# A three-layer cross network on one core: the first chunk's operands selected on TensorE, and two tables of kinds and the third weights' split rearranged

### What does this kernel compute?

```python
x0 = inputs                                   # (512, 39, 16), float32
xk = inputs
direct = []
for idx, (W, b) in enumerate(params):         # w0 (39,39,128), w1 and w2 (39,64,128)
    z = jnp.einsum('bhd,bkd,hks->bsd', x0, xk, W) + b[None, :, None]
    z = jax.nn.relu(z)
    if idx != n_layers - 1:
        half = z.shape[1] // 2
        xk = z[:, :half, :]
        direct.append(z[:, half:, :])
    else:
        direct.append(z)
logit = jnp.sum(jnp.concatenate(direct, axis=1), axis=-1)
```

### What does the change do?

The expanded operands of chunk 0 and of the two early couples of chunk 1 are no longer loaded. Instead the 39 plain fields of both chunks (`x_both`) and matrices of zeros and ones (`picks`) are loaded, and TensorE writes each couple's right-hand operand to PSUM by multiplying with such a matrix (`pick`): exactly in float32 for the first couple, and for the four others in one fast pass over the rounded fields (rows 0 to 38) and their remainders (rows 64 to 102) together. VectorE reads these operands from PSUM. ScalarE rounds the fields and the matrices; the remainder of x of chunk 0 is taken by VectorE, that of chunk 1 by GpSimd. GpSimd also takes over the second of the two sums of w0's halves, and waits for the last pick before it goes on. The left-hand operands are still loaded. In one go, ahead of the middle layer's eviction of chunk 0, ScalarE rounds all of w2, and GpSimd takes all its remainders ahead of its first couple of layer 2, where both were done piece by piece between couples. The tables of kinds of chunks 0 and 1 change for layers 1 and 2: the number of E couples goes from 7 and 7 to 7 and 5 in chunk 0, and from 3 and 1 to 4 and 0 in chunk 1. The order of the DMA issues at the start changes accordingly.

```diff
...
 KINDS_LAST = ("SDER", "SDSSSSSDES", "DSESESDSSD")
-KINDS_FIRST = ("EEEE", "EEEESEESED", "EESEESEEES")
+KINDS_FIRST = ("EEEE", "EEEESSEEED", "EESEESSSES")
 EARLY = 2
-KINDS_SECOND = ("EEER", "SDESSESDES", "SSDSESSSDS")
+KINDS_SECOND = ("EEER", "SSEEEDSSES", "DSSSDSSDSS")
 assert KINDS_SECOND[0].startswith(E * EARLY)
...
 REST_RAW = (2, 3)
+PICKED = TILES0 - 1
+PICK_ROWS = 64 + FIELDS
+PICKS = PICKED // 2 + EARLY
 REST_QUAD = 0
...
 def segments():
-    yield 0, 0, range(COUPLES[0])
+    for k in range(COUPLES[0]):
+        yield 0, 0, range(k, k + 1)
     yield 0, 1, range(EARLY)
...
-        early = spread[:, 3:5, :, :].rearrange("p q t c -> p (q t) c")[:, 0:1 + 2 * EARLY, :]
+        picking = spread[0:PICK_ROWS, SPREAD_RING - 1, :, :].rearrange("p t c -> p (t c)")
+        picks_raw = picking[:, 0:PICKED * 128].rearrange("p (t r) -> p t r", r=128)
+        x_raw = picking[:, PICKED * 128:PICKED * 128 + 2 * COLS].rearrange("p (a c) -> p a c", c=COLS)
         exact = sb("exact", [128, EXACT_RING, 2, COLS])
...
         lo = sb("lo", [128, LO_RING, 2, COLS], fp32r)
+        picks_rounded = lo[0:PICK_ROWS, 0, :, :].rearrange("p t c -> p (t c)")[:, 0:PICKED * 128].rearrange(
+            "p (t r) -> p t r", r=128)
+        x_split = lo[0:PICK_ROWS, 1, :, :]
+        early_left = raw[:, 1, 1, :]
         direct = sb("direct", [128, 2, COLS])
...
-        z = [pb(f"z{n}", [128, COLS]) for n in range(3)]
-        maps1 = pb("maps1", [128, COLS])
-        maps2 = pb("maps2", [128, COLS])
-        copies = pb("copies", [128, COLS])
+        z0_bank = pb("z0", [128, COLS])
+        z2_bank = pb("z2", [128, COLS])
+        z1_copies = pb("z1_copies", [128, 2, COLS])
+        maps = pb("maps", [128, 2, COLS])
         d_raw = pb("d_raw", [128, 2, COLS])
+        z = [z0_bank, z1_copies[:, 0, :], z2_bank]
+        copies = z1_copies[:, 1, :]
+        maps1, maps2 = maps[:, 0, :], maps[:, 1, :]
+        picked_pairs = [pair[:, :, :] for pair in (d_raw, maps, z1_copies, d_raw, z1_copies)]
...
+            load_x(0)
             load_fields(0, 0)
+            sp.dma_start(picks_raw[:, 2:, :], picks[:, 2:, :]).then_inc(picks_loaded[1], 16)
             sp.dma_start(w0_staged[:, W0_CUTS[1]:, :, :], w0[:, W0_CUTS[1]:, :, :]).then_inc(w0_loaded[1], 16)
-            load_fields(0, 1)
-            load_fields(0, 2)
+            load_x(1)
+            sp.dma_start(early_left, x_fields[1, :, 0, :]).then_inc(early_left_loaded, 16)
             sp.dma_start(w_exact[0][0:ROWS_REST, TILES0 - 1, :], w0_rest).then_inc(w0_rest_loaded, 16)
-            load_early(0)
-            load_early(1)
             for q in range(QUADS):
...
                     sp.dma_start(rest_fields, x_rest).then_inc(rest_fields_loaded, 16)
+            wait_multiplied(sp, 0, 0, COUPLES[0] - 1)
             load_fields(1, 0)
...
                         ahead = c == 1 and k < EARLY
-                        if ahead:
-                            dve.wait_ge(early_loaded[k], 16)
+                        if c == 0 or ahead:
+                            if ahead:
+                                dve.wait_ge(early_left_loaded, 16)
+                            elif k == 0:
+                                dve.wait_ge(fields_loaded[0], 16)
+                            if not rest and (c, k) != (0, 0):
+                                dve.wait_ge(picked, (k if c == 0 else COUPLES[0] - 1 + k) + 1)
                         elif k < 3:
-                            dve.wait_ge(fields_loaded[k], (c if c and k == 1 else c + 1) * 16)
-                        by = early[:, 0, :] if ahead else copies if c else field_copies
+                            dve.wait_ge(fields_loaded[k], (c - 1 if k == 1 else c if k == 2 else c + 1) * 16)
+                        by = early_left if ahead else copies if c else field_copies
                         first = 0 if rest else 1 + 2 * k
-                        by_field = (early if ahead else fields)[0:rows, first:first + tiles, :]
+                        by_field = fields[0:rows, first:first + tiles, :]
+                        if (c == 0 or ahead) and not rest:
+                            by_field = picked_pairs[k if c == 0 else COUPLES[0] - 1 + k]
                     else:
...
                         products, ready = d_raw[0:rows, 0:tiles, :], d_raw_ready
+                    if (layer, c, k) == (0, 0, 0):
+                        dve.wait_ge(first_picked, 1)
+                        nc.vector.tensor_tensor(products[:, 0, :], by_field[:, 0, :], by, ALU.mult).then_inc(
+                            first_multiplied, 1)
+                        dve.wait_ge(picked, 1)
+                        nc.vector.tensor_tensor(products[:, 1, :], by_field[:, 1, :], by, ALU.mult).then_inc(ready, 1)
+                        continue
                     nc.vector.tensor_tensor(products, by_field,
...
-            def sum_weights0(p):
-                a, e = W0_CUTS[p:p + 2]
-                dve.wait_ge(w0_loaded[p], 16)
+            def sum_weights0_first():
+                a, e = W0_CUTS[0:2]
+                dve.wait_ge(w0_loaded[0], 16)
                 nc.vector.tensor_tensor(w_exact[0][:, a:e, :], w0_staged[:, a:e, 0, :], w0_staged[:, a:e, 1, :],
-                                        ALU.add).then_inc(w0_summed, 1)
+                                        ALU.add).then_inc(w0_summed[0], 1)
+            def split_x0_lo():
+                dve.wait_ge(x_hi_ready, 1)
+                nc.vector.tensor_tensor(x_split[64:PICK_ROWS, 0, :], x_raw[64:PICK_ROWS, 0, :],
+                                        x_split[64:PICK_ROWS, 0, :].bitcast(fp32),
+                                        ALU.subtract).then_inc(x_lo_ready, 1)
             def multiply_rest():
...
             nc.vector.memset(rest_tile[:, :].bitcast(fp32), 0.0).then_inc(rest_cleared, 1)
-            for p in range(W0_PARTS):
-                sum_weights0(p)
-                multiply(0, 0, range(p, p + 1))
-            multiply(0, 0, range(W0_PARTS, COUPLES[0]))
+            split_x0_lo()
+            sum_weights0_first()
+            multiply(0, 0, range(COUPLES[0]))
             multiply(0, 1, range(EARLY))
...
+            def split_x1_lo():
+                pool.wait_ge(x_hi_ready, 2)
+                nc.gpsimd.tensor_tensor(x_split[64:PICK_ROWS, 1, :], x_raw[64:PICK_ROWS, 1, :],
+                                        x_split[64:PICK_ROWS, 1, :].bitcast(fp32),
+                                        ALU.subtract).then_inc(x_lo_ready, 1)
+            def sum_weights0_second():
+                a, e = W0_CUTS[1:3]
+                pool.wait_ge(w0_loaded[1], 16)
+                nc.gpsimd.tensor_tensor(w_exact[0][:, a:e, :], w0_staged[:, a:e, 0, :], w0_staged[:, a:e, 1, :],
+                                        ALU.add).then_inc(w0_summed[1], 1)
+            sum_weights0_second()
+            pool.wait_ge(w0_summed[1], 1)
+            pool.wait_ge(x_lo_ready, 1)
+            split_x1_lo()
+            pool.wait_ge(picked, PICKS)
             weights_split_lo(1, 4 * REST_AT)
...
                     weights0_split_lo()
-                    split[0] = 1
-                if (layer, c) == (2, 0):
-                    weights_split_lo(2, 2 * min(k + WEIGHTS_AHEAD, KEPT if k < KEPT else COUPLES[2]))
-                elif (layer, c) in ((0, 2), (2, 1)):
                     weights_split_lo(2, TILES)
-                if split[1:] == [len(RUNS[1]), len(RUNS[2])]:
                     weights_last_split_lo(2)
                     pool.wait_ge(weights_last_lo[2], 1)
-                    split[1] += 1
+                    split[0] = 1
                 split_lo(layer, c, k)
...
         def _(pe):
+            def pick(n):
+                c, k = divmod(n, COUPLES[0] - 1)
+                for t in range(2):
+                    if n == 0:
+                        mm = nc.tensor.matmul(picked_pairs[n][:, t, :], picks_raw[0:FIELDS, t, :], x_raw[0:FIELDS, 0, :],
+                                              start=True, stop=True)
+                        if t == 0:
+                            mm.then_inc(first_picked, 1)
+                    else:
+                        mm = nc.tensor.matmul(picked_pairs[n][:, t, :], picks_rounded[:, 2 * k + t, :],
+                                              x_split[:, c, :], start=True, stop=True)
+                mm.then_inc(picked, 1)
             def contract(layer, c, couples):
...
                     for p, (w, part, rows) in enumerate(passes):
+                        if (layer, c, k, p) == (0, 0, 0, 1):
+                            pe.wait_ge(picks_ready, 1)
+                            pe.wait_ge(x_lo_ready, 1)
+                            pick(1)
+                            pe.wait_ge(exact_ready, 1)
                         mm = nc.tensor.matmul(z_of(layer, c)[:, :], w[0:rows, :], part[0:rows, :],
...
                 nc.tensor.matmul(z[2][:, :], final[:, 0:OUT], final[:, :], start=True, stop=True)
-            contract(0, 0, range(COUPLES[0]))
```

(74 more changed lines are left out.)

### What did one profiled run look like?

One profiled execution on the slowest core, in us unless ns is written; L12 is line 12 of the kernel. 1 busy time (PEld: TensorE's weight loads), 2 busy tenths in 40 slices (PEclk: granted clock), 3 DMA queues, 4 the chain that ended last, 5 costly groups with the idle time before them and its releaser, 6 DMA issues.

```text
span 554.4 us, 6315 instructions
## 1 busy us (share of the span) xinstructions
PE 546.4 (99%) x2041; PEld 383.6 (69%) x2041; DVE 529.1 (95%) x483; ACT 388.0 (70%) x431; POOL 519.2 (94%) x231
## 2 busy tenths in 40 slices
PE   8899999999999999999999999999999999999997
PEld 3346577777777777777777777777777777777765
DVE  5679999999999999999999999999999999999986
ACT  1456586867868687786867768687786867778664
POOL 0578899999999999999999999999999999999996
PEclk9999999999999999999999999999999999999999
DMA  8999391845828276491846738285491936737000
GB/s 339 379 390 400 148 340 51 345 161 195 322 85 313 122 286 241 151 365 25 328 166 220 298 115 312 101 306 211 159 360 40 334 144 233 294 103 267 10 2 9
DMA packets 23272, 120.17 MB, mean 217 GB/s; under 512 B 3392, under 2 KB 4364, under 8 KB 13000
## 3 DMA queue, kind: packets, MB, share of 16 engines
q1 hardware_dynamic: 22952, 119.51, 58.5%
q10 hardware_dynamic: 288, 0.26, 0.1%
HBM read 118.46 MB, written 1.31 MB: 216 GB/s over the span
## 4 chain that ended last, share of the span: by engine, by line
PE 84%; DMA 5%; DVE 4%; POOL 3%; issue 2%; ACT 1%; SPq 1%; DVEq 0%; ACTq 0%; POOLq 0%
PE z L723 84%; DMA w_exact<-w 2%; DMA rest_lo<-lo 2%; POOL lo L590 2%; DVE raw L505 1%; DVE d_raw L505 1%; DMA rest_tile<-rest_hi 1%; DVE lo L520 1%; DVE exact L505 1%; POOL lo L635 0%; ACT hi L768 0%; ACT maps L787 0%; POOL w_lo L604 0%; SPq L369 0%; DVE sums L536 0%
## 5 line engine op out<-in xcount | busy, mean ns | idle before, releaser
L590 POOL TENSOR_TENSOR lo<-raw,hi 128x1024 fp32r<-128x1024 f32 x212 | 501.9, 2426 | 8.6 <-ACT hi L768 7.7
L768 ACT ACTIVATE hi<-raw 128x1024 fp32r<-128x1024 f32 x212 | 223.4, 1061 | 120.0 <-DVE raw L505 108.0
L505 DVE TENSOR_TENSOR raw<-spread,maps 128x1024 f32<-128x1024 f32 x198 | 235.7, 1214 | 2.9 <-DMA spread<-x_spread 1.9
L723 PE MATMUL z<-hi,w_hi 128*128 128x512 f32 x576 | 229.0, 398 | 0.6 <-ACT hi L768 0.5
L723 PE MATMUL z<-hi,w_lo 128*128 128x512 f32 x544 | 214.5, 394 | 0.0
L723 PE MATMUL z<-lo,w_hi 128*128 128x512 f32 x576 | 195.6, 429 | 0.7 <-POOL lo L590 0.7
L723 PE MATMUL z<-exact,w_exact 128*128 128x512 f32 (+1 forms) x322 | 150.5, 594 | 1.6 <-DVE exact L505 1.3
L723 PEld LDWEIGHTS z<-lo,w_hi 128*128 128x128 f32 x576 | 108.0, 188 | 46.6 <-issue 21.5
L723 PEld LDWEIGHTS z<-hi,w_hi 128*128 128x128 f32 x576 | 108.1, 188 | 32.0 <-issue 3.6
L723 PEld LDWEIGHTS z<-hi,w_lo 128*128 128x128 f32 x544 | 102.0, 188 | 25.0 <-issue 0.5
L723 PEld LDWEIGHTS z<-exact,w_exact 128*128 128x128 f32 (+1 forms) x322 | 60.3, 189 | 54.5 <-issue 42.7
(11 more groups left out here) (27 smaller groups left out, 78.9 us busy)
## 6 DMA issues: line engine op xcount, KB each, us to landing
spread<-x_spread SPq DMA_DIRECT2D x80, 1024.0 KB, 6.3
fields<-x_fields SPq DMA_DIRECT2D x31, 512.0 KB, 6.2
fields<-x_fields SPq DMA_DIRECT2D x15, 768.0 KB, 4.5
w_exact<-w SPq DMA_DIRECT2D x10, 256.0 KB, 12.0
spread<-x_fields SPq DMA_DIRECT2D x1, 768.0 KB, 8.8
rest_tile<-rest_hi SPq DMA_DIRECT2D x30, 24.0 KB
raw<-w SPq DMA_DIRECT2D x1, 512.0 KB, 5.9
spread<-x_fields SPq DMA_DIRECT2D x1, 512.0 KB, 9.7
```

The lines of the kernel that those rows point to most:

```text
L505: nc.vector.tensor_tensor(products, by_field, by[0:rows, :].unsqueeze(1).to_broadcast([rows, tiles, COLS]), ALU.mult).then_inc(ready, 1)
L590: nc.gpsimd.tensor_tensor(low_part(layer, c, k), raw[:, PLACE[S][layer, c, k] % RAW_RING, :, :], hi[:, place % HI_RING, :, :].bitcast(fp32 ...
L723: mm = nc.tensor.matmul(z_of(layer, c)[:, :], w[0:rows, :], part[0:rows, :], start=(step == FIRST_STEP[layer, c] and p == 0), stop=(step = ...
L768: nc.scalar.activation(hi[:, count % HI_RING, :, :], products, ACT.Copy).then_inc(hi_ready, 1)
```

### How long did it take before?

| what | value |
|---|---|
| median of 3 runs | 556.65 us (556.65 to 556.74) |
| the profiled execution | 556.52 us, of which the span is 554.4 us |
| TensorE matmul (PE) | 546.4 us busy, 99% of the span, 2041 records |
| TensorE weight load (PEld) | 383.6 us, 69% |
| VectorE (DVE) | 529.1 us, 95% |
| GpSimd (POOL) | 519.2 us, 94% |
| ScalarE (ACT) | 388.0 us, 70% |
| chain that ended last | PE 84%, DMA 5%, DVE 4%, POOL 3%, issue 2%, ACT 1% |
| DMA | 120.17 MB, mean 217 GB/s; 377 GB/s over the first 50 us |
| granted TensorE clock | full (1.0) in every slice |

### Did it help?

Run time went up by 5.0%.

| what | before | after |
|---|---|---|
| median (6 runs each) | 556.69 us (556.49 to 557.07) | 583.75 us (583.36 to 587.41) |
| profiled execution, its span | 556.52 us, 554.4 us | 583.36 us, 581.5 us |
| ratio after to before | | 1.0496, 95% interval 1.0471 to 1.0521 |

A forecast was written before the change was run, and what follows sets the result against it. TensorE, 99% busy, was taken to set the end almost alone, with VectorE and GpSimd close behind. The 2.2 us later start was given back; +0.4, -0.6 and -0.4 summed to -0.6 us, or 556.0 us, range 553.9 to 557.9.

The forecast's parts named there:

- 1.9 MB off the queue: DMA queue ahead of the first spread load: some 1.9 MB less to move, an estimate of 5.0 us at 377 GB/s.
- layer 1 would run without waits for data: Layer 1, once begun: about 16 us of dense passes (14 exact tiles, 17 fast passes), ending z1 near 36.9 us.
- +0.4: Middle layer's eviction: about 0.4 us late, ScalarE being free near 37.5 us after rounding w2.
- -0.6: Behind that eviction: two exact couples fewer (8 records, 3.5 us) become 12 fast passes (2.9 us).
- -0.4: Between 40 and 60 us: a transfer less to wait for and fewer small pieces between couples, 0.4 us saved.
- 20.9 us: Start of layer 1 on TensorE: later, at about 20.9 us instead of 18.69, behind the added picks.
- 3.7 us: Head of TensorE's queue: two exact tiles (about 1.8 us) and eight fast passes (1.9 us) added, 3.7 us in all.
- give the whole delay back: By the end of z1: the 2.2 us of later start given back in full, z1 ending near 36.9 us as before.
- 37.5 us forecast: ScalarE ahead of the middle layer's eviction: free near 37.5 us after five w2 rounding pieces, 2.9 us.
- the two remainders more: GpSimd, behind the middle layer's eviction: two remainders more, but w2's split already behind it; no size of its own.
- The danger named: Middle layer's eviction: w2 or its rounding late, a 2 us slip that VectorE and GpSimd never catch up: 558 us.

### Why was the prediction wrong: a load of 103 rows ran on one DMA engine of 16?

**The main cause.** The changed kernel took 583.75 us instead of 556.69 us because the four loads that feed the selection (the plain fields of chunks 0 and 1, and the selection matrices in two parts) are 103 rows high. While they ran, the DMA engines moved 25 GB/s at a busy share of 0.07, about one engine of 16. The same kernel with these loads padded with zeros to 128 rows, and nothing else changed, took 555.56 us; padded to 106 rows it took 568.79 us and moved 50 GB/s at a share of 0.14 in the slow stretch. The largest divisors up to 16 of 103, 106 and 128 are 1, 2 and 16, and the rate and the time follow them.

**The step that failed: transfers were priced by their bytes.** The prediction took 1.9 MB off the queue, priced them at the 377 GB/s of the first 50 us, and concluded that layer 1 would run without waits for data; for the arrival of the new operands themselves it had no term. It was right that fewer bytes move (118.30 instead of 120.17 MB). It did not ask over how many engines each new transfer is spread. A load of 206 KB takes 8.4 us by itself at 25 GB/s, an estimate (206 x 1024 / 25000), and with several of them under way the total stayed at 25 GB/s: the fields of chunk 0 were usable at 16.6 us instead of 4.2 us with 128 rows, and those of chunk 1 at 37.7 us instead of 9.2 us. Of the latter delay a good part is not the load's own: the issuing engine stood for 4.69 and 10.50 us at the two issues ahead of it, so it was issued at 17.08 us instead of 2.58 us. Loads of 128 rows beside the narrow ones were held up as well: the first part of w0 took 14.4 us from issue to landing, 5.1 us before.

**How the delay reached the end.** The fourth selection needs chunk 1's fields. It began at 39.91 us instead of 14.07 us with 128 rows, 25.84 us late. From there to the first eviction it took 5.98 us instead of 4.37 us, because TensorE, which had stood idle for about 9 us after its warm-up matmuls (eight at the very start) and for about 8 us before this selection, was granted half its clock (0.50 from 10 to 30 us, a mean of 0.63 from 38 to 46 us); four exact records there took 3.35 us instead of 1.88 us. That is 1.61 us. The two add up to the 27.45 us by which the first eviction was later (45.89 against 18.44 us), and the spans differ by 27.4 us (581.5 against 554.1). So the half clock costs about 1.6 us here, not the bulk; the slow matmuls before 38 us ran while the chain waited for data anyway. The two levels are those that the Trainium skill, "TensorE: Matmul & The Clock Gate", section "What's actually happening", gives as 1.2 and 2.4 GHz; the granted clock of 0.50 and 1.00 agrees.

**What held, and what did not.** With the loads at 128 rows the rest of the forecast can be read. The kernel then took 555.56 us where the kernel before took 556.83 us beside it: 1.3 us less, where the forecast's terms (+0.4, -0.6 and -0.4 us) sum to -0.6 us. That this lies near the 556.0 us forecast is in part luck, as the steps show:

- The selections were to delay the first matmuls of layer 1 from 18.69 to about 20.9 us. They came at 21.80 us. The forecast priced the selections at 3.7 us, which added to 18.69 would be 22.4 us, and gave no term for the 1.5 us between.
- Layer 1 was then to run without waits for data and give the whole delay back. It did run so: between 7 and 60 us VectorE waited 7.1 us for the repeated fields (`x_spread`) before, and not at all with the loads at 128 rows. But of the 3.1 us by which layer 1 began later, 2.1 us were given back; the middle layer's eviction came at 38.02 instead of 37.06 us.
- The +0.4 us was for ScalarE, busy with w2's early rounding, to be late for that eviction. ScalarE was through at 37.7 us, near the 37.5 us forecast, and waited 0.31 us for TensorE, so the rounding held up nothing there; the 0.96 us are TensorE's.
- The new tables and w2's split together give 1.0 us (555.56 against 556.59 us with the selection alone), where the forecast had -0.6 us for the tables and -0.4 us for fewer waits and small pieces, beside the +0.4 us for the rounding. How much of the 1.0 us is the tables' and how much the split's was not separated, and no run shows the -0.4 us by itself.
- GpSimd and VectorE, nearly full later on, did not turn the two remainders more into a loss.

**The danger named was not the one that struck.** The strongest way to the slower side was given as a late w2, or its rounding, that holds up the eviction by 2 us, for 558 us. That mechanism exists: in the kernel before with only the tables and w2's split changed, TensorE was done with the middle layer at about 37.6 us, but ScalarE rounded w2 until 39.9 us, 0.41 us of it waiting for the last pieces to land. The eviction came at 39.81 instead of 37.06 us, and the time was 559.11 us (ratio 1.0045, interval 1.0031 to 1.0059), part of it in runs with a slightly lower clock. With the selection, ScalarE began that rounding at 35.02 us instead of 36.54 us and was through before TensorE. In the changed kernel too the eviction waited 0.30 us for TensorE, so this was not what made it slow.

### What carries over to other kernels?

Price every new DMA by its shape before its bytes: look at the number of rows, and ask for the largest number up to 16 that divides it. It is 1, 2 and 16 for the 103, 106 and 128 rows run here, and other heights were not run. With loads of 103 rows in the queue the DMA engines moved 25 GB/s, with the same loads at 128 rows 364 GB/s, a factor of about 14, and the rows of zeros cost nothing that the time shows. A DMA share of 0.07 while TensorE sits idle is the mark of it in a profile. Such a load also holds up others beside it and the issues behind it, so the first wait that it ends is not the whole damage.

### What did the runs show of the hardware?

- The DMA engines moved 25 GB/s at a share of 0.07 while loads of 103 rows ran, 50 GB/s at 0.14 with 106 rows, and 364 GB/s at 0.99 with 128 rows.
- The engine that issues a DMA can itself be held while slow transfers are under way: the issue of w0's second part took 10.50 us with loads of 103 rows around it, 4.77 us with 106 rows, 0.43 us with 128.
- TensorE's granted clock fell to 0.50 after it had stood idle behind its warm-up matmuls, and one exact record then took 0.85 us from start to start instead of 0.43 us. With loads of 128 rows the selections followed the warm-up matmuls without a gap and the clock stayed full.
